# Reordering the first token block's work in a low-rank expert stage

### What does this kernel compute?

```python
x = x + _L0_ffn_ref(...)          # mixture of experts: sum of expert rows + weights @ down_proj_bias
def _L1_cond_ref(hidden_states, expert_ids, wi, wo, common_wi_a, common_wi_b, common_wo_a, common_wo_b,
                 experts_wi_a, experts_wi_b, experts_wo_a, experts_wo_b):
    B, S, D, F = (32, 128, 256, 1024)
    R_COMMON, R_DOMAIN, E = (16, 16, 8)
    ALPHA = 2.0
    ...
    hidden_i = jnp.einsum('bsd,fd->bsf', x, wi)
    hidden_i += ALPHA * jnp.einsum('bsr,fr->bsf', jnp.einsum('bsd,rd->bsr', x, common_wi_a), common_wi_b)
    hidden_i += _expert_lora(x, expert_ids, experts_wi_a, experts_wi_b)
    hidden_i = jax.nn.relu(hidden_i)
    hidden_o = jnp.einsum('bsf,df->bsd', hidden_i, wo)
    hidden_o += ALPHA * jnp.einsum('bsr,dr->bsd', jnp.einsum('bsf,rf->bsr', hidden_i, common_wo_a), common_wo_b)
    hidden_o += _expert_lora(hidden_i, expert_ids, experts_wo_a, experts_wo_b)
    return hidden_o
```

### Which lines change?

LATE goes from 2 to 1. On every engine the work of token block 0 is placed ahead of folds 6 and 7 and of block 1's work; biases 6 and 7, and the transposes of block 1, move into the first step of the up loop. The PSUM banks of folds, biases and low-rank products are assigned anew, with new waits.

```diff
-LATE = 2
+LATE = 1
+        def fold_bank(n):
+            return banks[4 + n if n < FW else 6 + n % 2]
+        def bias_bank(n):
+            return banks[n if n < 4 else 4 + n % 2]
+        def low_bank(t):
+            return banks[2 + min(t, 1)]
...
# TensorE
                 def folded(ns):
                     for n in ns:
-                        if n >= 4:
-                            pe.wait_ge(l_f, n - 3)
+                        if n >= FW:
+                            pe.wait_ge(l_f, n - 1)
...
                 def down_bias(n):
-                    wait(pe, l_b, n - 3)
+                    if n >= 6:
+                        pe.wait_ge(l_b, n - 1)
+                    elif n >= 4:
+                        pe.wait_ge(l_x, n - 3)
...
                 def sums_transposed(t):
-                        pe.wait_ge(l_f, FW + KT * t + KT)
+                        pe.wait_ge(l_f, (FW + FO) * t + KT * (1 - t))
...
                 def low_of(t):
-                        pe.wait_ge(l_b, XN)
+                        pe.wait_ge(l_b, 4)
...
-                folded(range(FW, FW + FO))
-                for n in range(4, XN):
+                folded(range(FW, FW + 2))
+                sums_transposed(0)
+                for n in (4, 5):
                     down_bias(n)
-                sums_transposed(0)
-                sums_transposed(1)
+                folded(range(FW + 2, FW + FO))
                 low_of(0)
...
                 def second(u, par, f):
                         if first(u):
+                            pe.wait_ge(l_b, XN)
                             pe.wait_ge(l_wl, OUT)
...
                             if f:
                                 second(u, par, f - 1)
+                            if first(u) and f == 0:
+                                for n in (6, 7):
+                                    down_bias(n)
+                                sums_transposed(1)
...
# ScalarE
-                for n in range(UP + FO):
+                for n in range(UP + 2):
                     split(n)
                 for n in range(KT):
                     x_hi(n)
+                for n in range(UP + 2, UP + FO):
+                    split(n)
...
# VectorE
                 def x_summed(n):
-                    if n == 0:
-                        dve.wait_ge(l_b, XN)
+                    dve.wait_ge(l_b, n + 1)
...
-                folded(range(FW, FW + FO))
-                for n in range(FW, XN):
-                    biased(n)
-                for t in range(2):
-                    for o in range(KT):
-                        rows_summed(t, o)
+                folded(range(FW, FW + 2))
+                for o in range(KT):
+                    rows_summed(0, o)
                 for n in range(KT):
                     x_summed(n)
                 for n in range(KT):
                     x_lo(n)
+                for n in (4, 5):
+                    biased(n)
+                folded(range(FW + 2, FW + FO))
                 low_masked(0)
                 low_lo(0)
+                for o in range(KT):
+                    rows_summed(1, o)
...
# VectorE, first step of the loop, after hid_lo of f = 0
+                            if first(u) and f == 0:
+                                for n in (6, 7):
+                                    biased(n)
```

More of the change, by code:

```diff
@@ L1710, in folded @@
                     for n in ns:
-                        if n >= 4:
-                            pe.wait_ge(l_f, n - 3)
+                        if n >= FW:
+                            pe.wait_ge(l_f, n - 1)
                         if n < FW:
                             k, f = n // 2, n % 2
-                            mm = pe.matmul(banks[4 + n % 4][:, :], cia[:, k * P:(k + 1) * P], cib[:, f * 512:(f + 1) * 512],
+                            mm = pe.matmul(fold_bank(n)[:, :], cia[:, k * P:(k + 1) * P], cib[:, f * 512:(f + 1) * 512],
                                            start=True, stop=True)
@@ L1719, in folded @@
                                 at = (2 * (n - FW) + g) * P
-                                mm = pe.matmul(banks[4 + n % 4][:, g * D:(g + 1) * D], coa[:, at:at + P], cob[:, :],
+                                mm = pe.matmul(fold_bank(n)[:, g * D:(g + 1) * D], coa[:, at:at + P], cob[:, :],
                                                start=True, stop=True)
@@ L1725, in down_bias @@
                     t, o = n // KT, n % KT
-                    wait(pe, l_b, n - 3)
-                    pe.matmul(banks[n % 4][:, :], db[Q * t:Q * t + EM, o * P:(o + 1) * P], cbT[Q * t:Q * t + EM, :],
+                    if n >= 6:
+                        pe.wait_ge(l_b, n - 1)
+                    elif n >= 4:
+                        pe.wait_ge(l_x, n - 3)
+                    pe.matmul(bias_bank(n)[:, :], db[Q * t:Q * t + EM, o * P:(o + 1) * P], cbT[Q * t:Q * t + EM, :],
                               start=True, stop=True).then_inc(l_b_ready, 1)
@@ L1748, in low_of @@
                     for k in range(KT):
-                        mm = mm3(pe, banks[3][:, :], [w[:, k, :] for w in eia2],
+                        mm = mm3(pe, low_bank(t)[:, :], [w[:, k, :] for w in eia2],
                                  [x[:, k, t * TB:(t + 1) * TB] for x in x2], k == 0, k == KT - 1)
@@ L1902, in folded @@
                             dve.wait_ge(l_wl, 1)
-                        bank = banks[4 + n % 4][:, :]
+                        bank = fold_bank(n)[:, :]
                         if n >= FW:
@@ L1910, in biased @@
                     at = x_piece(xT, n)
-                    dve.tensor_tensor(at, banks[n % 4][:, :], at, ALU.add).then_inc(l_b, 1)
+                    dve.tensor_tensor(at, bias_bank(n)[:, :], at, ALU.add).then_inc(l_b, 1)
                 def rows_summed(t, o):
@@ L1927, in low_masked @@
                     wait(dve, l_lowl, t - 1)
-                    dve.tensor_tensor(by(low[t % 2][:, :]), by(banks[3][:, :]),
+                    dve.tensor_tensor(by(low[t % 2][:, :]), by(low_bank(t)[:, :]),
                                       bcast(oh_lora[:, t * (TB // S):(t + 1) * (TB // S)], 2, S), ALU.mult).then_inc(l_low, 1)
```

### Where does the old version spend its time?

The page is one execution under the profiler, slowest core; times in us unless marked ns, Lnnn a source line. Parts: engine busy times, 40 slices in busy tenths (PEclk is TensorE's granted clock), DMA queues, the critical chain, the costliest instruction groups (busy, mean ns, idle before and its releaser), DMA issues. The chain is left out here.

```text
span 1591.9 us, 30625 instructions
## 1 busy us (share of the span) xinstructions
PE 1466.7 (92%) x10597; PEld 1302.3 (82%) x10597; DVE 921.2 (58%) x1796; ACT 673.0 (42%) x1393; POOL 644.0 (40%) x483
## 2 busy tenths in 40 slices
PE   5899999999699999999748999999998999899987
PEld 4799989998699999999647888888885788777776
DVE  5543444443688888433566777777775422366645
ACT  3365545654566665333223333333332211133364
POOL 3344554444777775000214555555545000122223
PEclk9999999998799999999659999999995999999989
DMA  6233443337444446000246555554326000021001
GB/s 225 68 114 112 146 147 130 104 132 258 173 159 160 160 159 227 1 1 1 109 146 205 134 134 132 134 133 92 71 35 187 0 1 1 18 71 31 2 7 47
DMA packets 105027, 165.87 MB, mean 104 GB/s; under 512 B 21017, under 2 KB 75266, under 8 KB 103726
## 3 DMA queue, kind: packets, MB, share of 16 engines
q1 hardware_dynamic: 91246, 145.00, 26.4%
q0 software_dynamic: 13632, 18.91, 7.0%
HBM read 120.52 MB, written 45.36 MB: 104 GB/s over the span
## 5 line engine op out<-in xcount | busy, mean ns | idle before, releaser
L940 DVE TENSOR_TENSOR hl<-hf,hh 128x256 fp32r<-128x256 f32 x152 | 127.1, 836 | 0.2
L746 PE MATMUL bank<-ring,x_hi 128*128 x284 | 120.3, 424 | 6.6 <-DVE x_lo L1528 6.6
L974 DVE TENSOR_TENSOR hf<-bank,ge 128x256 f32<-128x256 f32 x152 | 64.0, 421 | 103.2 <-ACT ge L916 101.5
L916 ACT ACTIVATE ge<-bank 128x256 f32<-128x256 f32 x152 | 58.2, 383 | 151.4 <-PE bank L748 151.3
L401 POOL TENSOR_TENSOR e_lo<-e_raw,e_hi 128x512 fp32r<-128x512 f32 x48 | 60.5, 1284 | 145.6 <-ACT e_hi L621 145.6
L748 PE MATMUL bank<-ring,x_lo 128*128 x284 | 113.0, 398 | 0.0
L747 PE MATMUL bank<-ring,x_hi 128*128 x284 | 112.8, 397 | 0.0
L1477 ACT ACTIVATE x_hi<-bank 128x256 fp32r<-128x256 f32 x71 | 27.2, 383 | 198.3 <-PE bank L1421 190.1
L379 POOL TENSOR_TENSOR qk<-rc,rs 128x512 f32<-128x512 f32 x64 | 81.1, 1278 | 68.1 <-DVE rs L686 66.8
L746 PE MATMUL bank<-xgh,w0h 128*128 128x256 f32 x304 | 87.7, 289 | 19.8 <-DVE xgl L987 12.4
L1337 POOL DMA_INDIRECT m_sums_even<-x_y,m_ids x36 | 62.4, 1734 | 79.8 <-DVE x_weight L1536 54.4
(11 more groups left out here) (395 smaller groups left out, 4608.2 us busy)
## 6 DMA issues: line engine op xcount, KB each, us to landing
ring<-m_split SPq DMA_DIRECT2D x8, 3072.0 KB, 10.9
m_split<-e_hi SPq DMA_DIRECT2D x48, 256.0 KB, 3.4
m_split<-e_lo SPq DMA_DIRECT2D x48, 256.0 KB, 3.7
w0s<-in_c_Wi SPq DMA_DIRECT2D x11, 1024.0 KB, 7.0
w1s<-in_c_Wi SPq DMA_DIRECT2D x11, 1024.0 KB, 6.7
w2s<-in_c_Wo SPq DMA_DIRECT2D x11, 1024.0 KB, 5.6
wsub<-in_c_wT SPq DMA_DIRECT2D x32, 256.0 KB, 3.1
e_raw<-in_m_guT SPq DMA_DIRECT2D x32, 256.0 KB, 4.3
```

What stands on the lines that cost most here:

```text
L746: pe.matmul(out, w[0], x[0], start=start, stop=False)
L916: act.activation(ge[f % 2][:, :], banks[f % 2][:, 0:SW], ACT.Gelu_apprx_tanh).then_inc(b_ge, 1)
L940: dve.tensor_tensor(hl[m % LAG][:, :], hf[m % 2][:, :], hh[m % LAG][:, :].bitcast(F32), ALU.subtract).then_inc(b_hl, 1)
L974: dve.tensor_tensor(hf[f % 2][:, :], banks[2 + f % 2][:, 0:SW], ge[f % 2][:, :], ALU.mult).then_inc(b_hf, 1)
```

### How fast was the old version?

| what | before |
|---|---|
| median of 3 runs | 1595.17 us |
| profiled execution, its own time | 1593.95 us |
| span in the profile | 1591.9 us |
| busy: TensorE matmul / VectorE / ScalarE / GpSimd | 92% / 58% / 42% / 40% |
| mean granted TensorE clock | 0.951 |

### What did the forecast say?

TensorE was taken to set the time only in part before the loop, and fully within it. Moved work 2.6 - 0.8 (earlier low-rank product) - 0.4 (clock back earlier) = 1.4 us more: 1596.5 us, range 1592.8 to 1599.9.

### Did it help?

Change in run time: +0.95%.

| what | before | after |
|---|---|---|
| median time | 1595.29 us (4 runs, 1594.68 to 1597.4) | 1610.95 us (4 runs, 1609.74 to 1611.12) |
| ratio to before, 95% interval | | 1.0095 [1.0081, 1.0110] |
| profiled execution, its own time / span | 1593.95 / 1591.9 us | 1611.02 / 1609.2 us |
| mean granted clock of TensorE | 0.951 | 0.944 |

The account below looks back on a forecast made before the run.

Parts of the forecast that it names:

- The scatter moved ahead of the stage's start: Ahead of the low-rank stage: its 1.55 us let the rows come about 1 us sooner and may hold the start as long.
- The row sums of block 0 could start 3.5 us earlier: VectorE, with two folds less ahead of the sums, could start them at some 1217.5, about 3.5 us earlier.
- The first low-rank product starts 0.8 us earlier: TensorE, token block 0: the product that the steady loop needs first starts at 1227.4 instead of 1228.20, a 0.8 us gain.
- The wait for the fold banks: Low-rank stage: the fold banks wait for one more fold of VectorE, taken for 1 to 1.5 us.
- The biases and transposes that move into the loop: Between two up products: biases 6 and 7 cost 1.7 us, eight transposes 0.9 us, at full clock; clock back earlier gains 0.4.
- The strongest other way: Wait for VectorE's row sums, 4.81 us, closes wholly and clock returns 3 us sooner: 1591.5 us; faster had chance 0.15.

### Why was the prediction wrong?

The prediction said no change (1596.5 us, within 1592.8 to 1599.9); the kernel takes 1610.95 us. The main cause is a scatter of GpSimd that now stands at the end of the expert stage and holds the barrier to the next one: TensorE waits 6.33 us there and not 0.82. Setting LATE back to 2 in the changed kernel took it from 1610.95 to 1603.54 us, which is 7.4 of the 15.7 us (5.5 us of them the wait itself). The second cause is a split of GpSimd (the subtraction that forms the low half of a weight). It now stretches a VectorE instruction that TensorE waits for, and after that wait the clock falls. Having GpSimd hold this split until the first low-rank vector was ready took the kernel on to 1599.72 us, 3.8 us less. Third, splits of GpSimd kept the row sums slow, so that the gain that should have paid for the moved work did not come. Having GpSimd also hold another split until block 0's row sums were done took the kernel to 1596.31 us, 3.4 us less, where the kernel of before took 1596.02 beside it. The three were taken one upon the other; what the two holds give with LATE = 1 no run shows.

- *The scatter moved ahead of the stage's start lets the rows come 1 us sooner and may hold the start back as long.* This is the step that failed first. It took the delay for about 1 us and let it cancel against the rows that come sooner, so that the scatter stood at nothing in the sum. The start came 5.5 us later: TensorE waited 6.33 us for the barrier and not 0.82. The scatter is issued at 1200.05 us; its row ends 1.55 us later, its data land 3.7 us after the issue, and the barrier lets the engines go at about 1206.6. LATE = 1 alone in the old kernel gave 1602.69 us, 7.0 us more than before, with TensorE's wait at the barrier at 5.77 us. Rows that come sooner gained nothing there: the wait before the transposes was 4.79 us. The 1.55 us of its row had been taken for its length. The Trainium skill, Perfetto Trace Analysis, section DMA Instruction — SWDGE (GPSIMD), says that such a row ends when the descriptors have been generated and not when the data have moved; the trace agrees (1.55 us against 3.7 us to the landing). What the barrier does in the 2.9 us between landing and release no run here shows.
- *The row sums of block 0 could start 3.5 us earlier.* Right in number, in part by luck: they started 16.37 us after the first fold (1223.06 - 1206.69) and not 19.84 us. The first four folds took 7.16 us, at half clock throughout behind the long wait for the barrier, where they took 5.89 us before. With LATE = 2 and one split held back they took 5.89 us again, and the sums started 15.11 us after the first fold, 4.7 us earlier than before. But the two sums then took 3.97 us, nearly as long as the four had taken (4.13 us), since GpSimd split eib and wo beside both. The prediction took the 4.13 us as given and did not ask what ran beside them (GpSimd was done with wo at 1223.36 us, some way into the four). TensorE's wait before the transposes stayed at 4.67 us (4.81 before). With both splits of GpSimd held back, the two took 1.28 us and the wait was 1.99 us.
- *The first low-rank product starts 0.8 us earlier.* Near in number, by terms that offset each other: it comes 26.86 us after the first fold, before 27.06 us, so 0.2 us are gained. The wait for the fold banks, taken for 1 to 1.5 us, was 1.21 us. But the slow row sums and the slow first folds took most of what the shorter list ahead gave: with LATE = 2 and both splits held back it came 22.35 us after the first fold.
- *The biases and transposes that move into the loop cost 1.7 + 0.9 us, at the full clock that returns at 1231 to 1234, 0.4 us sooner for the change.* Wrong: they took 3.78 and 1.97 us, and most of the up product behind them ran at half clock as well. The full clock did return, at about 1236, but GpSimd's split of eoa stretched VectorE's low_lo (the low half of the first low-rank vector) from 0.69 to 2.33 us, TensorE stood still for 2.31 us, and the clock was at half for the next 10 us. With LATE = 2 and that split held back the hole was 0.69 us, the clock stayed at full and the moved work took 1.98 and 1.09 us, which is close to the forecast. The term that was missing is the hole: the sum put nothing for TensorE's wait ahead of the first masked product.
- *The strongest other way, 1591.5 us, if the hole of 4.81 us closes and the clock returns 3 us sooner.* Even with LATE = 2 and both splits of GpSimd held back, where that hole was down to 1.99 us and the clock stayed up, the kernel only came level with before. From the first fold to the transposes of block 2 it took 40.13 us, and before 41.29. What moves into the loop was nearly free before: the biases lay beside the folds and ahead of the 4.81 us that TensorE waited anyway, and the transposes of block 1 in the wait for x_lo.

On contention, the Trainium skill, GPSIMD Engine Reference, section Specifications, says that GpSimd shares its SBUF interfaces with VectorE and contends with VectorE instructions that read two SBUF inputs. Both stretched instructions read two SBUF inputs, and the trace agrees: 3.97 us against 1.28, 2.33 us against 0.69. Three VectorE additions with one input from PSUM kept 0.63 us each (1.89 us) beside GpSimd's splits in the kernel before. On the clock, the Trainium skill, TensorE: Matmul & The Clock Gate, section HAM oscillation, describes waits between bursts of products after which the next burst starts throttled. The trace agrees in kind: behind a hole of 2.31 us the next products ran at half clock, behind one of 1.69 us the fall came after three more products, and behind holes of 0.69 us it did not come.

### What carries over to other kernels?

When work is moved to another place in the order, look for what now runs beside it on every engine and not only at what it stood in front of: here background splits on GpSimd, for which nothing waited yet, cost 3.8 and 3.4 us by slowing VectorE. A DMA that the compute engines never wait for can still hold a barrier at a stage's end, by more than the length of its row. And a wait of TensorE just after its clock came up can be dear: here 6 to 10 us of the work behind it ran at half.

### What did the runs show of the hardware?

- A scatter issued by GpSimd shortly before a barrier delayed the barrier by 5.0 to 5.5 us (TensorE's wait 5.77 and 6.33 us, else 0.82), though its row lasts 1.55 us and its data land in 3.7 us.
- Two 128x512 f32 sums of VectorE from SBUF take 1.28 us alone, and 3.97 us beside GpSimd's subtractions: three times as long. GpSimd pays less: two of its 128x512 subtractions take 2.54 us alone and 3.38 us beside them. Additions with one input from PSUM were not stretched (three in 1.89 us).
- The stretched low_lo of VectorE ended 0.55 us after the GpSimd subtraction that ran when it began, in three traces: at 1240.23 and 1239.68 us after the change, 1234.34 and 1233.79 with LATE = 2, and 1234.59 and 1234.04 with the moved work put back. Alone it takes 0.69 us, so it seems to have worked only once GpSimd was done.
- A hole of 1.69 to 2.31 us in TensorE's work, shortly after its clock had risen, was followed by 6 to 10 us at half clock. With biases on 8 rows and transposes at the same place but holes of 0.69 and 0.49 us the clock stayed at full, and in the old order with LATE = 1 it stayed there behind a hole of 0.83 us. The length of the hole does not decide alone: at the stage's start before, behind a wait of 0.82 us, the clock was at half from about 1202.4 us on, 1.3 us into the folds.
